# Loading the next layer's weights in nine parts instead of two

## The edit

The load of a layer's projections becomes six transfers (query, key and value, for each half of the heads), and the load of the rest becomes three (`w1`, `wo`, and `w2` with the biases and the norm's scale and shift). Each part has a semaphore of its own, and its readers wait for that one. At the start only layer 0 is loaded; layer 1 is loaded during layer 0. Each later part is issued when the last tile of the layer before has been through the instructions that read it. The score banks get an index by half, with the same bank in both halves.

```diff
-def load_projections(sp, a, k, layer):
-    n = layer % 2
-    sp.dma_start(k["w_qkv"][:, n, :], a["weights"][layer, :, 0:3 * INNER]).then_inc(k["s_qkv_in"][n], 16)
-
-def load_weights(sp, a, k, layer):
-    n = layer % 2
-    sp.dma_start(k["weights"][:, n, :], a["weights"][layer, :, 3 * INNER:]).then_inc(k["s_rest_in"][n], 16)
+def load_projection(sp, a, k, layer, h, kind):
+    cols = weight_columns(h, kind)
+    sp.dma_start(k["w_qkv"][:, layer % 2, cols], a["weights"][layer, :, cols]).then_inc(k["s_qkv_in"][kind][h], 16)
+
+REST = {"w1": slice(W_AT["w1"], W_AT["wo"]), "wo": slice(W_AT["wo"], W_AT["w2"]), "w2": slice(W_AT["w2"], W_COLS)}
+
+def load_rest(sp, a, k, layer, name):
+    lo, hi = REST[name].start, REST[name].stop
+    sp.dma_start(k["weights"][:, layer % 2, lo - 3 * INNER:hi - 3 * INNER], a["weights"][layer, :, lo:hi]).then_inc(k["s_rest_in"][name], 16)
...
-        load_projections(sp, a, k, 0)
-        load_weights(sp, a, k, 0)
-        load_projections(sp, a, k, 1)
-        load_weights(sp, a, k, 1)
+        for kind in range(3):
+            for h in range(2):
+                load_projection(sp, a, k, 0, h, kind)
+        for name in ("wo", "w1", "w2"):
+            load_rest(sp, a, k, 0, name)
...
+        def next_projection(t, h, kind):
+            layer = t // WTILES
+            if layer + 1 < DEPTH:
+                sp.wait_ge(k["s_qkv_in"][kind][h], weights_in(t))
+                need(sp, projected[kind][h], WTILES * layer)
+                load_projection(sp, a, k, layer + 1, h, kind)
+
+        def next_rest(t, name, users):
+            layer = t // WTILES
+            if layer + 1 < DEPTH:
+                sp.wait_ge(k["s_rest_in"][name], weights_in(t))
+                for user in users:
+                    need(sp, user, WTILES * layer)
+                load_rest(sp, a, k, layer + 1, name)
...
-        for t in range(TILES):
-            layer, j = t // WTILES, t % WTILES
-            if j == WTILES - 1 and 1 <= layer < DEPTH - 1:
-                sp.wait_ge(f_added, WTILES * layer)
-                load_weights(sp, a, k, layer + 1)
-            for h in range(2):
-                shift_values(t, h)
-            if j == 0 and 1 <= layer < DEPTH - 1:
-                for kind in range(3):
-                    for h in range(2):
-                        sp.wait_ge(projected[kind][h], WTILES * layer)
-                load_projections(sp, a, k, layer + 1)
+        for step in range(STEPS):
+            body(step)
+        # body(step), with t = WTILES * step, in this order:
+                shift_values(t, 0)
+                shift_values(t, 1)
+                next_projection(t, 0, 0)
+                next_projection(t, 1, 0)
+                next_projection(t, 0, 1)
+                next_projection(t, 1, 1)
+                next_projection(t, 0, 2)
+                next_projection(t, 1, 2)
+                shift_values(t + 1, 0)
+                shift_values(t + 1, 1)
+                next_output(t)      # next_rest(t, "wo", out_made)
+                next_up(t)          # next_rest(t, "w1", (gate_made, value_made))
+                next_down(t)        # next_rest(t, "w2", (f_added,))
+                shift_values(t + 2, 0)
+                shift_values(t + 2, 1)
...
         def project(t, h, kind):
             if t % WTILES == 0:
-                pe.wait_ge(k["s_qkv_in"][t // WTILES % 2], weights_in(t))
+                pe.wait_ge(k["s_qkv_in"][kind][h], weights_in(t))
...
         def ffn_gate(t):
             bank_turn(GATE_BANK, gate_ready, t + 1)
+            if t % WTILES == 0:
+                pe.wait_ge(k["s_rest_in"]["w1"], weights_in(t))
...
         def ffn_normT(t):
+            if t % WTILES == 0:
+                act.wait_ge(k["s_rest_in"]["w2"], weights_in(t))
```

More of the change, by code:

```diff
@@ L199, in decoder @@
             k["s_" + name] = ctx.enter_context(nc.semaphore("front_" + name))
-        k["s_qkv_in"] = [ctx.enter_context(nc.semaphore(f"qkv_weights_in_{n}")) for n in range(2)]
-        k["s_rest_in"] = [ctx.enter_context(nc.semaphore(f"other_weights_in_{n}")) for n in range(2)]
+        k["s_qkv_in"] = [[ctx.enter_context(nc.semaphore(f"{n}_weights_in_{h}")) for h in range(2)] for n in "qkv"]
+        k["s_rest_in"] = {n: ctx.enter_context(nc.semaphore(f"{n}_weights_in")) for n in REST}
         with ExitStack() as part:
@@ L773, in stack @@
     QK_BANK = ((0, 3), (3, 2))
-    SCORE_BANK, PROB_BANK, ATT_BANK = 4, (0, 0), (2, 0)
+    SCORE_BANK, PROB_BANK, ATT_BANK = (4, 4), (0, 0), (2, 0)
     def W(t, name):
@@ L781, in weights_in @@
     def weights_in(t):
-        return 16 * (t // WTILES // 2 + 1)
+        return 16 * (t // WTILES + 1)
     def need_back(eng, t, h):
@@ L805, in shift_values, with next_up, next_output, next_down @@
             sp.dma_start(v_back[WIN:P, j, cols], v_own[0:P - WIN, j, cols]).then_inc(back_in[j][h], 16)
-        sp.wait_ge(zeroed, ZEROED)
-        for t in range(TILES):
-            layer, j = t // WTILES, t % WTILES
-            if j == WTILES - 1 and 1 <= layer < DEPTH - 1:
-                sp.wait_ge(f_added, WTILES * layer)
-                load_weights(sp, a, k, layer + 1)
-            for h in range(2):
-                shift_values(t, h)
-            if j == 0 and 1 <= layer < DEPTH - 1:
-                for kind in range(3):
-                    for h in range(2):
-                        sp.wait_ge(projected[kind][h], WTILES * layer)
-                load_projections(sp, a, k, layer + 1)
+        def next_projection(t, h, kind):
[11 more added lines that the diff above has]
+                load_rest(sp, a, k, layer + 1, name)
+        def next_up(t):
+            next_rest(t, "w1", (gate_made, value_made))
+        def next_output(t):
+            next_rest(t, "wo", out_made)
+        def next_down(t):
+            next_rest(t, "w2", (f_added,))
+        def body(step):
+            if on(step):
+                t = WTILES * step
+                shift_values(t, 0)
[13 more added lines that the diff above has]
+                shift_values(t + 2, 1)
+        sp.wait_ge(zeroed, ZEROED)
+        for step in range(STEPS):
+            body(step)
         for j in range(WTILES):
@@ L853, in project @@
         def project(t, h, kind):
-            if t == 1 and t not in x_waited and SCORE_BANK not in turn:
+            if t == 1 and t not in x_waited and SCORE_BANK[0] not in turn:
                 for _ in range(7):
-                    pe.matmul(bank[SCORE_BANK][:, 0:C_COLS], ident, const[:, :], start=True, stop=True)
+                    pe.matmul(bank[SCORE_BANK[0]][:, 0:C_COLS], ident, const[:, :], start=True, stop=True)
             b = PROJ_BANK[h][kind]
@@ L887, in scores @@
             for hp in range(2):
-                bank_turn(SCORE_BANK + hp, diff_ready[h], t + 1)
+                bank_turn(SCORE_BANK[h] + hp, diff_ready[h], t + 1)
             if t == 0 and h == 0:
@@ L893, in scores @@
             for hp in range(2):
-                pe.matmul(bank[SCORE_BANK + hp][:, 0:2 * P], ident_r[:, :], mask_r[:, 1 if j == 0 else 0, :], start=True, stop=False,
+                pe.matmul(bank[SCORE_BANK[h] + hp][:, 0:2 * P], ident_r[:, :], mask_r[:, 1 if j == 0 else 0, :], start=True, stop=False,
                           skip_group_check=True)
@@ L906, in scores @@
                                 last = pe.matmul(
-                                    bank[SCORE_BANK + hp][o:o + WIN, col:col + 64], qT[r, pair, WIN * w:WIN * w + WIN],
+                                    bank[SCORE_BANK[h] + hp][o:o + WIN, col:col + 64], qT[r, pair, WIN * w:WIN * w + WIN],
                                     kT[r, pair, P * j + WIN * w:P * j + WIN * w + 64], start=False, stop=True,
@@ L942, in out_proj @@
                 if t % WTILES == 0:
-                    pe.wait_ge(k["s_rest_in"][t // WTILES % 2], weights_in(t))
+                    pe.wait_ge(k["s_rest_in"]["wo"], weights_in(t))
             pe.wait_ge(att_ready[h], t + 1)
@@ L1360, in root, with half_scores @@
             ins.then_inc(roots_ready if n == ROOT_STEPS - 1 else root_done, 1)
-        def half_scores():
-            both = banks[:, SCORE_BANK * 512:SCORE_BANK * 512 + 1024].rearrange("p (b x) -> p b x", b=2)[:, :, 0:2 * P]
+        def half_scores(h):
+            both = banks[:, SCORE_BANK[h] * 512:SCORE_BANK[h] * 512 + 1024].rearrange("p (b x) -> p b x", b=2)[:, :, 0:2 * P]
             return both.rearrange("p b (c s) -> p b c s", s=64)
@@ L1368, in score_max @@
             need(dve, diff_ready[h], t)
-            dve.tensor_reduce(smax[:, h, :].rearrange("p (b c) -> p b c", b=2), half_scores(), AX.X,
+            dve.tensor_reduce(smax[:, h, :].rearrange("p (b c) -> p b c", b=2), half_scores(h), AX.X,
                               ALU.max).then_inc(max_ready[h], 1)
@@ L1374, in score_sub @@
             need(dve, probT_made[h], t)
-            dve.tensor_tensor(prob[:, h, :].rearrange("p (b c s) -> p b c s", b=2, s=64), half_scores(),
```

(1 more changed line is left out.)

## The program it belongs to

```python
def attn_layer(x, Wqkv, qs, ksc, Wo):
    q, k, v = split(x @ Wqkv)              # 16 heads of 64, x is (tokens, 128)
    q, k = rotate(l2norm(q) * qs), rotate(l2norm(k) * ksc)
    out = local_attention(q, k, v)         # windows of 32, each looks at itself and the one before
    return out @ Wo

def ffn_layer(x, g, b, W1, b1, W2, b2):
    a, gate = split((layernorm(x) * g + b) @ W1 + b1)
    return a * gelu(gate) @ W2 + b2

for i in range(6):
    x = attn_layer(shift_tokens(x), Wqkv[i], ..., Wo[i]) + x
    x = ffn_layer(shift_tokens(x), ..., W1[i], ..., W2[i], ...) + x
```

## Baseline

| what | before |
|---|---|
| median of 3 runs | 407.56 us (405.01 to 423.0) |
| the profiled execution: its time, and the span of its slowest core | 405.06 us, 403.3 us |
| busy, share of the span: PE, DVE, ACT, POOL | 92%, 79%, 61%, 55% |
| chain that ended last: PE, DVE, ACT, issue, DMA | 60%, 15%, 11%, 10%, 2% |
| projection loads: 6 of 1,536 KB, median us from issue to landing | 8.6 |
| loads of the rest: 6 of 1,049 KB, median us from issue to landing | 9.0 |
| copies of values into `v_back`: us to landing, lowest, median, highest | 1.9, 2.9, 7.4 |

### Its profile

One profiled execution on the slowest core, in us unless ns is written; L12 is line 12 of the kernel. 1 busy time (PEld: TensorE's weight loads), 2 busy tenths in 40 slices (PEclk: granted clock), 3 DMA queues, 4 the chain that ended last, 5 costly groups with the idle time before them and its releaser, 6 DMA issues.

```text
span 403.3 us, 13315 instructions; the slowest of 8 cores (399.0 to 403.3 us)
## 1 busy us (share of the span) xinstructions
PE 370.2 (92%) x5184; PEld 274.2 (68%) x5184; DVE 320.5 (79%) x946; ACT 244.0 (61%) x488; POOL 223.5 (55%) x211
## 2 busy tenths in 40 slices
PE   5878889799999999999999999799999999999974
PEld 2644565368866678766688756687676887668864
DVE  2375769898779998699986899586999869998751
ACT  1333552576774777747867568477478675686731
POOL 1571327697417885258972569542589725698300
PEclk9699999899999999999999999899999999999995
DMA  8980000121000750006600046100066000130000
GB/s 201 279 281 2 0 2 0 39 83 29 2 3 22 242 149 4 2 0 213 199 3 2 2 158 223 32 4 2 2 223 187 3 3 1 41 91 20 3 15 7
DMA packets 8501, 27.96 MB, mean 69 GB/s; under 512 B 1323, under 2 KB 2296, under 8 KB 6904
## 3 DMA queue, kind: packets, MB, share of 16 engines
q1 hardware_dynamic: 8208, 26.28, 21.5%
q10 hardware_dynamic: 232, 0.83, 0.7%
HBM read 18.26 MB, written 0.20 MB: 46 GB/s over the span
## 4 chain that ended last, share of the span: by engine, by line
PE 60%; DVE 15%; ACT 11%; issue 10%; DMA 2%; POOL 1%; DVEq 0%; ACTq 0%; POOLq 0%
PE banks L867 16%; PE banks L935 9%; PE banks L876 6%; PE banks L968 5%; PE banks L946 5%; PE banks L906 5%; PE banks L986 3%; PE banks L894 2%; ACT pbd L1151 2%; ACT pbd L1150 2%; DVE prob L1375 2%; DMA front_x<-in_x 2%; DVE f_h L1427 1%; PE banks L917 1%; PE banks L471 1%
## 5 line engine op out<-in xcount | busy, mean ns | idle before, releaser
L1258 POOL TENSOR_TENSOR qk_c<-qk_c,qk_s 128x512 f32<-128x512 f32 x72 | 91.0, 1277 | 46.4 <-DVE qk_s L1333 46.0
L867 PE MATMUL banks<-w_qkv,x_shift 128*128 128x512 f32 x216 | 106.6, 605 | 0.0
L1264 POOL TENSOR_TENSOR qk_c<-qk_c,nrm 128x512 f32<-128x512 f32 x72 | 73.9, 1043 | 36.4 <-DVE nrm L166 35.9
L1116 ACT ACTIVATE sq<-banks 128x512 f32<-128x512 f32 x72 | 43.3, 602 | 30.6 <-PE banks L867 30.6
L1326 DVE TENSOR_TENSOR qk_c<-banks,rot 128x512 f32<-128x512 f32 x72 | 48.7, 677 | 10.4 <-ACT sq L1116 10.3
L1269 POOL TENSOR_TENSOR prob<-prob,pinv 128x512 f32<-128x512 f32 x36 | 37.4, 1045 | 32.8 <-DVE pinv L1386 32.8
L867 PEld LDWEIGHTS banks<-w_qkv,x_shift 128*128 128x128 f32 x216 | 35.8, 193 | 20.9 <-issue 19.8
L1339 DVE TENSOR_REDUCE ssq<-sq 128x8 f32<-128x512 f32 x72 | 47.0, 673 | 0.8 <-ACT sq L1116 0.8
L1333 DVE TENSOR_TENSOR qk_s<-banks,rot 128x512 f32<-128x512 f32 x72 | 47.7, 676 | 0.0
L876 PEld LDWEIGHTS banks<-const,qk_c 128*128 128x128 f32 x288 | 34.5, 146 | 17.3 <-issue 15.8
L876 PE MATMUL banks<-const,qk_c 128*128 128x128 f32 x288 | 42.9, 284 | 2.3 <-POOL qk_c L1264 2.3
(11 more groups left out here) (155 smaller groups left out, 666.7 us busy)
## 6 DMA issues: line engine op xcount, KB each, us to landing
w_qkv<-in_weights SPq DMA_DIRECT2D x6, 1536.0 KB, 8.6
v_back<-v_own SPq DMA_DIRECT2D x36, 192.0 KB, 2.9
weights<-in_weights SPq DMA_DIRECT2D x6, 1049.0 KB, 9.0
v_back<-v_own SPq DMA_DIRECT2D x24, 64.0 KB, 2.9
front_only<-in_front_consts ACTq DMA_DIRECT2D x1, 772.5 KB, 6.3
front_packed<-in_front_weights SPq DMA_DIRECT2D x1, 487.0 KB, 9.9
front_x<-in_x SPq DMA_DIRECT2D x1, 256.0 KB, 6.2
const<-in_consts SPq DMA_DIRECT2D x1, 192.0 KB, 6.7
```

What stands on the lines that cost most here:

```text
L867: pe.matmul(bank[b][:, :], x_shift[:, tok], w_qkv[:, t // WTILES % 2, cols], start=True, stop=True).then_inc(projected[kind][h], 1)
L1116: act.activation(sq[:, h, kind, :], bank[PROJ_BANK[h][kind]][:, :], ACT.Square).then_inc(squared[kind][h], 1)
L1258: pool.tensor_tensor(x, x, qk_s[:, kind, cols], ALU.add).then_inc(rotated[kind][h], 1)
L1264: pool.tensor_tensor(x, x, bcast(nrm[:, t % 2, h, HH * kind:HH * kind + HH], 2, DH), ALU.mult).then_inc(normed[kind][h], 1)
```

## Timing with the edit

The kernel now needs 1.5% more time.

The changed kernel takes 412.81 us (median of 4 runs, 411.65 to 413.85); the kernel before, timed with it again, takes 407.27 us. The ratio of the changed kernel to the one before is 1.0154, with a 95% interval from 1.0098 to 1.021: slower by about 5.5 us.

What follows compares the result with a forecast made beforehand. TensorE was taken to bound the stack of layers (busy 48.4 of 50 us from 120 to 170 us). The terms summed to 0 plus or minus 1 us on 407.56, giving 407 us, range 403 to 411.

Steps and rivals of the forecast that it cites:

- SyncE's time: SyncE's issues between layers: five more transfers take about 2.7 us and fit where it is idle, from 130.61 to 135.52.
- the readers: Copies of values and projections in the layers: each lands before its reader needs it, with 10 us and more to spare.
- The rival of the forecast: In five layers, nine parts hold back value copies, TensorE waits some 2 us each: 418 us; slower by over 2%: 0.07.
- small packets: Loads in shorter rows: smaller packets cost little, as 2 KB rows moved 282 GB/s while busy against 300 in the next stretch.
- the sum is 0 plus or minus 1 us: Whole kernel: all effects of the change together come to 0 plus or minus 1 us on 407.56 us.
- the move of layer 1's load: Layer 1's 2.6 MB goes from the first 30 us into layer 0's time; nothing to win at the start, no cost counted.

## Review

### Why the prediction was wrong

**Main cause.** Moving layer 1's 2.6 MB of weights from the start of the kernel into layer 0 made TensorE wait there for its own instructions, which are fetched through the same DMA engines. With the nine parts kept and layer 1's load put back at the start, the kernel took 406.5 and 407.1 us instead of 412.8, and a core on average 402.0 us, as before (402.1). With that load moved in two whole transfers a core took 403.7 us, and with nine, on the same chip, 403.8. With layer 1 loaded at the start and the loads of layers 2 to 5 left out, a core took 398.2 us, and the stops were gone. That the stops are waits for instructions shows in their ends: in the profiles of all eight runs there are 253 stops over 0.3 us in the layers for which the profile names no wait, and each ends 1.2 to 1.8 us after a packet of the instruction queue.

**The outcome.** Forecast were 407 us, a range of 403 to 411, and a chance of 0.87 for "within 2%". Measured were 412.81 us, slower by 1.5% (interval 1.0% to 2.1%): within the 2%, but past the range, and a loss where none was forecast. That it stayed within 2% is luck, since the sum had no term for what happened.

**Right: SyncE's time.** The five more issues were to cost about 2.7 us and to fit where SyncE has nothing to do. Six take 2.94 us where one took 0.40, and end 2.1 us before the next copy.

**Right: the readers.** Copies of values and weights were to arrive 10 us and more before they are read. No wait of TensorE for either appears. The rival of the forecast, copies held back until TensorE waits some 2 us in each of five layers, did not happen.

**Right: small packets.** 14,549 packets instead of 8,501 for the same bytes raised the share of the DMA engines that the queue of loads and copies takes from 21.5% to 22.7%, and with layer 1 at the start they cost no time that shows.

**Wrong: "the sum is 0 plus or minus 1 us".** The step that failed is the account of what the move of layer 1's load, out of the first 30 us and into layer 0, touches. It asked only when the weights are issued and read, and put the move itself at nothing, as if a transfer without a waiting reader were free; it cost a core 2.6 us on average in layer 0. The DMA engines also bring TensorE's program, 42 packets of 16,384 bytes, and in layer 0 that fetch had had the engines nearly to itself: a DMA share of 0.11 from 70 to 120 us before, 0.32 after. The stops on five of the six cores that lost time there begin at one product, the 47th in the second series of 64 score products. The packet of instructions that this product waits for ran at 79.7 to 81.9 us on every core before, in time; after, it ran at 82.8 to 84.2 us on those five, and they stopped for 1.1 to 1.9 us. On the slowest core the next packet then stood 8.5 us behind it instead of 5.1 on that core before. The Trainium skill, "DMA: Bandwidth & Descriptors", section "Queues, rings and completion order", says that a DMA engine takes turns between its queues, one packet at a time. The trace has 6.5 us between those two in which 1.36 MB of other data passed and no instruction packet ran; it does not record when the packet was asked for, so no run here shows whether the engines kept to such turns.

**Where the time went.** Between the same products in both profiles, the eight cores lost on average 2.6 us in layer 0 (the 240th to the 960th matmul: 52.6 us before, 55.2 after), 0.6 us ahead of it, 0.9 and 1.0 us in the stretches with layers 2 and 3 (matmuls 1,920 to 2,880 and 2,880 to 3,840), and nothing after. The slowest core of after has 8.8 us more than the slowest of before: 0.9 at the start, 2.3 in layer 0, 7.0 in layer 2 and −1.5 elsewhere. Such stops were in the trace of before, up to 3.0 us in layers 2 and 3, just where weights are loaded, and none over 0.3 us in layer 0, where none were; that comparison would have warned of the loss. On the slowest core of before one stands in layer 3:

```profile
255.92 0.68 PE L917 MATMUL banks<-const,prob 128*128 128x128 f32 x4 [2.41 <-issue]
```

**Open.** The change was measured twice. Why layers 2 and 3 lost more than before in the first measurement was not settled: their loads did not move, and the cores arrive there at other times after layer 0. The first measurement's cost (406.1 − 402.1 = 4.0 us a core) and the second's (403.8 − 402.1 = 1.7, with 409.65 us for a whole run) differ, and the cause of that is open too. The runs that put nine parts beside two were made where the cost was 1.7 us; whether nine parts had a share in the larger cost was not tested. Where on its way the fetch is held up, at the DMA engines or behind them, the traces do not show.

### What to carry to other kernels

A transfer that nobody waits for can still have a price (here 1.7 to 4.0 us a core) if an engine with many short instructions runs beside it: look for idle time that the profile puts down to "issue", at the same instruction on several cores, and see whether bulk loads run there. Put bulk loads where TensorE executes few instructions for its time (here the front: two of the 42 instruction packets run in its 75 us), and leave them out of stretches of many tiny products. When one number is the slowest of eight cores, look at the spread: here the span of one core stayed within 0.2 us of what it was and that of another grew by 10.9 us.

### What the hardware showed beyond the question

A stop can cost more than itself. On the slowest core TensorE stopped for 4.15 us, from 195.1 to 199.3 us, and the granted clock stood at 0.50, the level of 1.2 GHz, from 198.3 to 205.2 us, so that layer 2 took 7.0 us more than on the slowest core of before (windows of core 5). In the run with the loads split by rows, all eight cores stop for 5.0 to 6.9 us in layer 3, and on all eight the granted clock falls to 0.50 before that stop is over.

```profile
190.00:195.00 5.00, 5.00 (x94) 3.19 (x93) 4.81 (x16) 3.44 (x8) 3.16 (x4) 1.00 0.91 231
195.00:200.00 5.00, 0.85 (x62) 0.70 (x52) 0.94 (x2) 1.93 (x3) 3.62 (x4) 0.83 1.03 279
200.00:205.00 5.00, 5.00 (x30) 2.66 (x17) 3.19 (x6) 1.60 (x3) 1.04 (x1) 0.50 0.40 104
205.00:210.00 5.00, 4.67 (x110) 3.40 (x108) 4.55 (x10) 3.21 (x6) 4.30 (x4) 0.98 0.19 56
```

Transfers split by partitions, into parts of 16 and 32 rows of 12,288 bytes, made the median packet take 1.13 to 1.29 us instead of 0.46 us, and a core 428.8 us on average; split by columns over all 128 partitions, into rows of 2,048 bytes, at the same places, a core took 403.8 to 406.1 us.
